# The causal mask of two in five score slots, applied after the exponential by GpSimd instead of before it by TensorE

### What is the reference?

```python
x = x + attention(layernorm(x))
x = x + routed_ffn(layernorm(x))

def attention(x):                       # inside: q, k RMS-normed and rotated
    attn = einsum('bhqd,bhkd->bhqk', q, k) * scale
    attn = where(causal, -inf, attn)    # causal: key later than query
    attn = softmax(attn)
    return einsum('bhqk,bhkd->bhqd', attn, v) @ w_proj.T
```

### What does the change do?

In slots 1 and 4 of each group the mask products are left out, and the score products close the accumulation. Once the exponential of such a slot is written, GpSimd multiplies its four diagonal blocks (128 x 512 elements) in place with `kept`, ones where the query is not before the key and zeros elsewhere, which VectorE makes once. TensorE waits for both of these products of a group before it multiplies key block 1. The 64 new products are put between GpSimd's other work in a fixed order. The branch for far-off scores (`exact`) keeps its masks on TensorE; the new products run in it too.

```diff
+CUT = (1, 4)
+def diagonal(s):
+    at = [unit_of(kb, gg)[1] // P for gg, kb in blocks_of(s)]
+    return slice(at[0], TT, (at[-1] - at[0]) or TT)
 ...
+        kept = sb("kept", [P, P])
 ...
-                        nc.tensor.matmul(bank[:, at:at + T - kb * P], ..., start=(n == 0), stop=False)
+                        ins = nc.tensor.matmul(bank[:, at:at + T - kb * P], ..., start=(n == 0),
+                                               stop=(not exact and s in CUT and n == len(blocks) - 1))
 ...
-                    else:
+                    elif s not in CUT:
                         rows = slice(64 * hh, 64 * hh + 64)
                         ins = nc.tensor.matmul(out, later_b[rows, :], sooner_b[rows, :]..., start=False, stop=True)
 ...
                 if kb == 1:
-                    pe.wait_ge(exp_done, n * SLOTS + 5)
+                    pe.wait_ge(cut, (n + 1) * len(CUT))
 ...
+            def prepare_kept():
+                ncv.tensor_scalar(kept[:, :], const[:, C_MASK:C_MASK + P], -1.0, None, ALU.is_ge).then_inc(kept_ready, 1)
 ...
+            def cut_future(b, j, s):
+                pool.wait_ge(exp_done, (b * NQ + j) * SLOTS + s + 1)
+                heads = pt[:, j % 2, s * SW:(s + 1) * SW].rearrange("p (h a n) -> p h a n", h=2, n=P)[:, :, diagonal(s), :]
+                ncg.tensor_tensor(heads, heads, kept[:, :].unsqueeze(1).unsqueeze(1).broadcast_to([P, 2, 2, P]), ALU.mult)\
+                   .then_inc(cut, 1)
 ...
             def first_body():
+                cut_future(0, 0, 4)
+                cut_future(0, 1, 1)
+                cut_future(0, 1, 4)
+                cut_future(0, 2, 1)
+                cut_future(0, 2, 4)
                 rotate_sin(2)
+                cut_future(0, 3, 1)
                 split(2, 0)
+                cut_future(0, 3, 4)
                 split(2, 1)
             def body(b):
+                cut_future(b, 0, 1)
                 if b >= 2:
                     lines(b - 2, 1)
+                cut_future(b, 0, 4)
+                cut_future(b, 1, 1)
+                cut_future(b, 1, 4)
                 rotate_sin(b + 2)
+                cut_future(b, 2, 1)
                 lines(b - 1, 0)
+                cut_future(b, 2, 4)
+                cut_future(b, 3, 1)
                 split(b + 2, 0)
+                cut_future(b, 3, 4)
                 hidden(b - 1)
                 split(b + 2, 1)
             def body_6():
                 add_beta(0)
+                cut_future(6, 0, 1)
                 lines(4, 1)
+                cut_future(6, 0, 4)
                 products(0)
+                cut_future(6, 1, 1)
                 add_beta(1)
+                cut_future(6, 1, 4)
+                cut_future(6, 2, 1)
                 spline_out(0, 0)
+                cut_future(6, 2, 4)
                 spline_out(1, 0)
+                cut_future(6, 3, 1)
                 hidden(5)
+                cut_future(6, 3, 4)
             def body_7():
                 lines(5, 0)
+                cut_future(7, 0, 1)
                 lines(5, 1)
+                cut_future(7, 0, 4)
+                cut_future(7, 1, 1)
+                cut_future(7, 1, 4)
                 scale(0)
+                cut_future(7, 2, 1)
                 hidden(6)
+                cut_future(7, 2, 4)
                 lines(6, 0)
+                cut_future(7, 3, 1)
                 products(1)
+                cut_future(7, 3, 4)
```

More of the change, by code:

```diff
@@ L211, in build @@
         scratch = nc.dram_tensor("stacks", [B, 2, H, HD, 6, T], BF16, kind="Internal").ap()
-        (const_in, w_in, wqkv_in, vec_in, base_ready, spread_out, slope_ready, late_normed, late_scaled, late_out, x0_in, x1_in, xr_in, out_done, scr_done,
+        (const_in, cut, kept_ready, w_in, wqkv_in, vec_in, base_ready, spread_out, slope_ready, late_normed, late_scaled, late_out, x0_in, x1_in, xr_in, out_done, scr_done,
          wsc_ready, rope_ready, zeros_ready,
@@ L225, in build @@
          stat3, mv3, ln3, r03, nw3, yn_ready, centred, beta_in, out_ready, last_ready) = [sem(n) for n in (
-            "const_in w_in wqkv_in vec_in base_ready spread_out slope_ready late_normed late_scaled late_out x0_in x1_in xr_in out_done scr_done "
+            "const_in cut kept_ready w_in wqkv_in vec_in base_ready spread_out slope_ready late_normed late_scaled late_out x0_in x1_in xr_in out_done scr_done "
             "wsc_ready rope_ready zeros_ready "
@@ L451, in scores @@
                         bank = psS[:, (j * SLOTS + s) % 2, 512 * hh:512 * hh + 512]
-                        nc.tensor.matmul(bank[:, at:at + T - kb * P],
-                                         stk[64 * hh:64 * hh + depth, j, gg, kb * P:(kb + 1) * P],
-                                         stq[64 * hh:64 * hh + depth, j, gg, kb * P:T], start=(n == 0), stop=False)
+                        ins = nc.tensor.matmul(bank[:, at:at + T - kb * P],
+                                               stk[64 * hh:64 * hh + depth, j, gg, kb * P:(kb + 1) * P],
+                                               stq[64 * hh:64 * hh + depth, j, gg, kb * P:T], start=(n == 0),
+                                               stop=(not exact and s in CUT and n == len(blocks) - 1))
                 for hh in range(2):
-                    on_diagonal = [(unit_of(kb, 2 * hh + gg)[1] - 512 * hh) // P for gg, kb in blocks]
-                    first, step = on_diagonal[0], (on_diagonal[-1] - on_diagonal[0]) or TT
                     bank = psS[:, (j * SLOTS + s) % 2, 512 * hh:512 * hh + 512].rearrange("p (a n) -> p a n", n=P)
-                    out = bank[:, first:TT:step, :]
+                    out = bank[:, diagonal(s), :]
                     shape = [len(blocks), P]
@@ L1661, in _ @@
             prepare_masks(1)
+            prepare_kept()
             split(0, 0)
@@ L1837, in _ @@
             split(1, 1)
+            pool.wait_ge(kept_ready, 1)
+            cut_future(0, 0, 1)
             first_body()
```

### What did one profiled run look like?

The page is one execution under the profiler, slowest core; times in us unless marked ns, Lnnn a source line. Parts: engine busy times, 40 slices in busy tenths (PEclk is TensorE's granted clock), DMA queues, the critical chain, the costliest instruction groups (busy, mean ns, idle before and its releaser), DMA issues.

```text
span 333.7 us, 6731 instructions
## 1 busy us (share of the span) xinstructions
PE 258.7 (78%) x2368; PEld 117.4 (35%) x2368; DVE 255.4 (77%) x869; ACT 249.7 (75%) x435; POOL 102.6 (31%) x106
## 2 busy tenths in 40 slices
PE   0652199999998999999999999998798998940020
PEld 0321033244334444445444344544233444520010
DVE  1878864753989798889879888673947998969876
ACT  1252298997996999899889989997979787182850
POOL 4000302231234032505323250439165245226300
PEclk9995569999999999999999999997979999985555
DMA  5605545236215313432451162135121000004022
GB/s 144 198 4 176 149 132 186 76 116 202 64 51 189 96 49 94 161 89 62 155 156 48 49 202 83 49 108 178 48 57 41 1 2 2 0 1 127 0 63 63
DMA packets 37031, 30.65 MB, mean 92 GB/s; under 512 B 3584, under 2 KB 36992, under 8 KB 36992
## 3 DMA queue, kind: packets, MB, share of 16 engines
q1 hardware_dynamic: 36480, 29.57, 29.2%
q10 hardware_dynamic: 512, 0.59, 0.6%
HBM read 15.46 MB, written 14.68 MB: 90 GB/s over the span
## 4 chain that ended last, share of the span: by engine, by line
PE 52%; DVE 21%; ACT 18%; issue 4%; DMA 3%; POOL 1%; DVEq 0%; SPq 0%; ACTq 0%
PE psO L484 16%; PE psS L452 9%; ACT pt L786 8%; PE psA L402 6%; PE psC L384 4%; PE psA L552 3%; PE psS L466 3%; PE psC L518 2%; PE psA L384 2%; PE psC L504 2%; DVE rest L1246 2%; ACT parts L779 2%; DVE oT L1288 2%; DMA xs<-x 2%; ACT xf L840 1%
## 5 line engine op out<-in xcount | busy, mean ns | idle before, releaser
L786 ACT ACTIVATE pt<-psS 128x1024 f32<-128x1024 f32 x160 | 158.7, 1029 | 14.5 <-PE psS L466 14.3
L484 PE MATMUL psO<-pt,vaug 128*32 128x512 f32 (+3 forms) x1024 | 96.7, 452 | 0.0
L452 PE MATMUL psS<-stq,stk 48*128 48x256 bf16 (+3 forms) x512 | 66.8, 309 | 15.8 <-DMA stk<-stacks 10.6
L1708 POOL TENSOR_TENSOR sine<-zn,swt 128x512 f32<-128x512 f32 x14 | 21.8, 1574 | 102.5 <-DVE zn L1209 102.5
L452 PEld LDWEIGHTS psS<-stq,stk 48*128 48x128 bf16 x512 | 19.9, 95 | 78.4 <-ACT pt L786 35.2
L466 PE MATMUL psS<-sooner_b,later_b 64*128 64x256 bf16 (+1 forms) x320 | 44.2, 256 | 0.0
L484 PEld LDWEIGHTS psO<-pt,vaug 128*32 128x32 f32 x1024 | 20.6, 108 | 26.8 <-issue 26.3
L1716 POOL TENSOR_TENSOR parts<-rest,parts 128x512 bf16<-128x512 f32 x14 | 16.2, 1161 | 40.9 <-DVE parts L1250 40.9
L402 PE MATMUL psA<-wqkv,xnT 128*128 128x384 f32 x52 | 23.9, 543 | 1.9 <-DVE xnT L1187 1.7
L384 PE MATMUL psA<-const,hot 128*128 128x128 f32 x16 | 3.7, 315 | 20.4 <-DVE hot L1375 20.4
L1724 POOL TENSOR_TENSOR line<-u,const 128x224 f32<-128x224 f32 x16 | 9.2, 573 | 32.6 <-DVE u L1333 32.6
(11 more groups left out here) (180 smaller groups left out, 507.4 us busy)
## 6 DMA issues: line engine op xcount, KB each, us to landing
stacks<-parts SPq DMA_DIRECT2D x16, 384.0 KB, 2.6
stq<-stacks SPq DMA_DIRECT2D x64, 96.0 KB, 2.2
stk<-stacks SPq DMA_DIRECT2D x62, 96.0 KB, 2.3
stacks<-parts SPq DMA_DIRECT2D x16, 256.0 KB, 2.9
xs<-x SPq DMA_DIRECT2D x8, 256.0 KB, 4.7
stacks<-parts SPq DMA_DIRECT2D x16, 128.0 KB, 2.5
out<-xs SPq DMA_DIRECT2D x7, 256.0 KB, 2.4
out<-xs SPq DMA_DIRECT2D x2, 128.0 KB, 1.9
```

The source lines that it names most:

```text
L452: nc.tensor.matmul(bank[:, at:at + T - kb * P], stk[64 * hh:64 * hh + depth, j, gg, kb * P:(kb + 1) * P], stq[64 * hh:64 * hh + depth, j, ...
L484: ins = nc.tensor.matmul(psO[32 * c:32 * c + VW, m % 2, kb * P:T], vaug[:, b % 3, kb, at:at + VW], pt[:, j % 2, u * SW + off:u * SW + off ...
L786: nc.scalar.activation(pt[:, j % 2, s * SW:(s + 1) * SW], psS[:, (j * SLOTS + s) % 2, :], ACT.Exp).then_inc(exp_done, 1)
L1708: ins = ncg.tensor_tensor(b4[:, :, :, a:a + half], z4[:, :, :, c:c + half], sw[:, :, :, a:a + half].broadcast_to([P, 2 * TT, H, half]), AL ...
```

### What were the times without the change?

| | |
|---|---|
| median of 3 runs | 334.7 us (331.65 to 336.04) |
| profiled execution, its own time | 335.47 us |
| span of its trace | 333.7 us |
| TensorE matmul busy | 258.7 us (78%) |
| VectorE busy | 255.4 us (77%) |
| ScalarE busy | 249.7 us (75%), of it 158.7 us in 160 exponentials |
| GpSimd busy | 102.6 us (31%) |
| mask products (L466) | 320 matmuls, 256 ns mean |
| mean granted TensorE clock | 0.899 of full speed |
| chain that ended last | PE 52%, DVE 21%, ACT 18%, issue 4%, DMA 3%, POOL 1% |

### Did it help?

The edit cost 36.5% of the run time.

The changed kernel takes 456.73 us (median of 4 runs, 454.94 to 456.92), the kernel before 334.49 us in the same comparison: a ratio of 1.3655, 95% interval 1.3557 to 1.3754. It is slower by 122 us.

What follows compares the result with a forecast made beforehand. The prediction took TensorE's waits for GpSimd's in-order cuts as the limit: 68 us gross, less 16 us given back and 7 us of masks, plus 8 us slow clock, about 53 us more: 388 us, range 360 to 410.

Steps and rivals of the forecast that it cites:

- The side: Whole kernel: slower, with chance 0.91; faster 0.05, within 2% 0.04.
- the main mechanism: GpSimd works in order; TensorE, before the kb=1 products, waits for second cuts standing behind lines and the split.
- the price of the slow clock: TensorE after idle time: a 384-column set takes 1.51 us instead of 0.85, 8 us over a dozen waits.
- the 16 us that other engines were to give back: At each wait: one exponential in hand and VectorE getting ahead meanwhile give back some 16 us.
- Waits of TensorE: Before the kb=1 products: 27 us behind lines, 29 us behind the split, 12 us in the last two batches; gross 68 us.
- The waits behind `lines`: Second cut of j=2, behind lines(b-1, 0): 5.4 us too late, in five batch bodies, 27 us.
- The wait behind the split: Second cut of j=3, behind the split: 4.8 us too late, in six batch bodies, 29 us.
- 7 us of masks saved: TensorE's mask products that lay on the path, left out: 7 us given back, of at most 13 us off TensorE.

### Why was the prediction right in its direction and far too small?

The prediction said: GpSimd works through its program in order, the products that TensorE waits for stand behind work whose input comes late, so TensorE waits in every batch and the kernel is slower, 388 us in a range of 360 to 410. It took 456.7 us. The side and the main mechanism were right; the size was wrong by a factor of 2.3 (53 us forecast, 122 us measured). The steps that failed are the price of the slow clock, which was put at 8 us and was about 42 us, and the 16 us that other engines were to give back, which did not come off the time.

Four kernels separate the place of the 64 products in GpSimd's program from their load (median times; the one with the places of the change and one-element products was timed once):

| | products of 512 elements | products of one element |
|---|---|---|
| places of the change | 456.7 us | 418.1 us |
| each ahead of the late work | 380.8 us | 332.0 us |

**The main cause of the measured time: the order.** TensorE stood still 80.8 us ahead of the attention products until GpSimd's mask product came, and behind 15 of these 20 waits the attention products ran at half clock (1.51 us in place of 0.85). With nothing changed but the order of GpSimd's program, the 64 products ahead of the late work, the kernel took 380.8 us in place of 456.7 us, and those waits fell to 9.0 us. With the places kept and each product cut to one element, it still took 418.1 us, with 50.8 us of waits. So the places are worth 76 us with the load and 86 us without it.

**The second cause: the load, mainly on VectorE.** It is worth 39 us in the places of the change and 49 us in the early places. While a GpSimd product read SBUF, VectorE's instructions with two inputs in SBUF stood still until it ended: one on 4 elements a partition took 1.12 us in place of 0.16 us. With all products in early places VectorE was busy 305.5 us in place of 255.4 us, and the chain that ended last ran through VectorE for 51% of the span in place of 21%. With early places and one-element products the kernel took 332.0 us, a ratio of 0.9917 (0.9886 to 0.9949): order and load together account for all of the slowdown, and a fill of nearly the same length in place of each product gave 352.6 us. So of the 47 us that were left once the order was right, 28 us went when GpSimd no longer read SBUF (the fill is also 0.16 us shorter, 10 us over 64). Some 18 us stayed with the fills. There VectorE was busy 276.8 us, 21.4 us more than before, most of it in instructions with one input in SBUF; TensorE still waited 6.2 us for fills. How the 18 us divide between these was not tested. The Trainium skill, page "SBUF — State Buffer", section "SBUF: two separate sides", states an exclusive lock on a port pair that VectorE and GpSimd share, held for the whole instruction, and says that a VectorE instruction with two SBUF inputs meets it only against a GpSimd instruction that reads SBUF. The traces agree with that rule: 1.37 us beside a reading product and 0.39 us beside a fill, for the same VectorE instruction.

The terms of the forecast, one by one:

- *Waits of TensorE, forecast at 68 us before anything is given back.* 80.8 us measured, in 20 waits. The waits behind `lines` (the gate lines of the batch before) were forecast at 5.4 us in each of five batches and came out at 6.66 us in a middle one. The product took 1.30 us in place of the 1.16 us of another GpSimd instruction of its size, and a VectorE instruction ahead of the input of `lines` stood still for 1.13 us in place of 0.16 us while a GpSimd product ran; the hold of VectorE was missing from the forecast altogether. The wait behind the split (GpSimd's step that makes a third bfloat16 piece for a later batch) was forecast at 4.8 us and measured at 4.36 us. A wait of 4.1 us in the first stage and short ones of 1.1 us behind the other `lines` of four batches had not been forecast.
- *16 us given back, by an exponential that ScalarE has in hand and by VectorE getting ahead.* This step failed. In a batch of the kernel before TensorE was busy 29.92 of 30.10 us, so it had next to no idle time in which to catch up. A kernel without mask and product in these slots has the same 2240 matmuls as the changed kernel; against it TensorE's idle time rose from 331.0 - 252.9 = 78.1 us to 453.0 - 295.3 = 157.7 us, 79.6 us, nearly all of the 80.8 us of waits. In one batch period the idle time rose by 12.2 us and the three waits are 12.1 us. ScalarE had no store of finished slots to live on: it sat idle 85.3 us ahead of its exponentials, in place of 14.5 us. VectorE did get ahead, and without that the wait behind the split would be longer: with the first wait of a batch taken away, it grew from 4.36 to 6.81 us. But in the changed kernel VectorE then sat idle 7.46 us for a piece from ScalarE, and the chain from that piece through VectorE and GpSimd to TensorE kept the wait at 4.36 us.
- *8 us for the slow clock.* This is the term that was mis-sized most. For the same 2240 matmuls TensorE was busy 295.3 us in place of 252.9 us, 42 us more. The prediction had taken one slow product of 0.66 us extra for each wait; after the long waits not one product but all the work of the next 5 to 9 us ran at a granted clock of 0.50. The clock is enough for all of the 42 us: TensorE's busy time multiplied by what the granted clock lacked of full speed, added up over stretches of 1 us, is 58 us, against 10 us in the kernel without mask and product.
- *7 us of masks saved.* With the mask products simply left out the kernel took 332.9 us, a ratio of 0.9972 (0.9936 to 1.0008): nothing that can be told from zero, although TensorE was busy 5.8 us less.

TensorE's idle time and its longer busy time add up to the difference of the two spans with the same matmuls: 79.6 + 42.4 = 122.0 us (453.0 - 331.0).

### What carries over to other kernels?

When work moves to an idle engine, look not at its share but at its place in that engine's program: what stands ahead of it there, and when that work's input comes. In this kernel a wait put into TensorE's stream cost its length and the half clock of the work right behind it: 42 us on top of 80.8 us of waits. With one-element products in the same places the waits were down to 50.8 us, and TensorE's busy time was still 38 us longer (291.2 - 252.9), so shorter waits need not bring the clock back. GpSimd work is not free for VectorE either: 64 products in early places made VectorE busy 50 us longer, so count which of its instructions run beside them. And try first what the removal alone is worth: here leaving out the mask products gained nothing that could be told from none.
